# Attention heads normalised through memory instead of by transposes, and the work bank copied ahead of the exponential

**Trace summary.** How to read it: one execution, slowest core, us unless ns; L and a number is a source line. 1 busy time by engine, 2 the same in 40 slices (tenths; PEclk the granted TensorE clock), 3 DMA queues, 4 the chain that set the end, 5 groups by cost and what they waited for, 6 DMA issues and landing times. The chain is left out here.

```text
span 2855.0 us, 40653 instructions
## 1 busy us (share of the span) xinstructions
PE 2305.2 (81%) x13550; PEld 1155.7 (40%) x13550; DVE 1941.5 (68%) x4549; ACT 1534.8 (54%) x2426; POOL 912.4 (32%) x851
## 2 busy tenths in 40 slices
PE   4799999999665799999757688379859999984698
PEld 2334444443453233333246455256522333323465
DVE  5788888887545888888562444577568888864343
ACT  2477666777523477777652333255427777772122
POOL 0232223330034243544024300435416545413211
PEclk7799999999878799999988899589969999996899
DMA  7565555651145121222016100456242121204242
GB/s 242 179 189 179 179 183 175 201 173 45 60 154 176 47 66 49 59 56 68 24 71 205 59 1 1 173 207 224 102 125 68 52 63 52 63 24 149 95 148 74
DMA packets 193506, 318.32 MB, mean 111 GB/s; under 512 B 29285, under 2 KB 155272, under 8 KB 188564
## 3 DMA queue, kind: packets, MB, share of 16 engines
q1 hardware_dynamic: 177764, 266.31, 29.9%
q0 software_dynamic: 15536, 49.41, 5.1%
HBM read 164.41 MB, written 151.59 MB: 111 GB/s over the span
## 5 line engine op out<-in xcount | busy, mean ns | idle before, releaser
L1816 DVE CUSTOM_DVE_ANT_0 decay_junk<-decay_scores_q,decay_corr 128x512 bf16<-128x512 f32 x512 | 338.4, 685 | 110.2 <-PE decay_scores_q L1553 108.4
L1733 ACT ACTIVATE decay_probs<-decay_scores_k 128x512 f32<-128x512 f32 x512 | 294.4, 597 | 188.9 <-PE decay_scores_k L1572 155.0
L2426 ACT ACTIVATE latent_probs<-latent_scores,latent_escale 128x1024 f32<-128x1024 f32 x256 | 281.8, 1116 | 134.2 <-PE latent_scores L2305 133.1
L2426 ACT ACTIVATE rope_probs<-rope_scores,rope_escale 128x1024 f32<-128x1024 f32 x256 | 282.7, 1115 | 132.3 <-PE rope_scores L2305 130.8
L2503 DVE TENSOR_REDUCE rope_mx<-rope_scores 128x2 f32<-128x1024 f32 x256 | 308.6, 1222 | 58.4 <-PE rope_scores L2292 56.9
L2503 DVE TENSOR_REDUCE latent_mx<-latent_scores 128x2 f32<-128x1024 f32 x256 | 307.6, 1221 | 51.1 <-PE latent_scores L2292 50.5
L1553 PE MATMUL decay_scores_q<-decay_KS,decay_QS 96*128 96x512 bf16 x512 | 204.5, 400 | 35.7 <-DVE decay_mx L1816 23.3
L1569 PE MATMUL decay_scores_k<-decay_QS,decay_KS 99*128 99x384 bf16 (+3 forms) x512 | 156.8, 307 | 14.6 <-DMA decay_QS<-decay_mT 6.9
L2318 PE MATMUL latent_out_heads<-latent_probs,latent_Vaug 128*32 128x512 f32 x1024 | 139.7, 618 | 6.7 <-ACT latent_Osb L2417 4.1
L2318 PE MATMUL rope_out_heads<-rope_probs,rope_Vaug 128*32 128x512 f32 x1024 | 137.2, 608 | 5.9 <-ACT rope_Osb L2417 4.1
L1597 PE MATMUL decay_out_heads<-decay_probs,decay_Vaug 128*32 128x512 f32 x1024 | 139.8, 619 | 0.8 <-DVE decay_probs L1828 0.8
(11 more groups left out here) (455 smaller groups left out, 5129.7 us busy)
## 6 DMA issues: line engine op xcount, KB each, us to landing
decay_KS<-decay_parts_dram SPq DMA_DIRECT2D x64, 384.0 KB
decay_QS<-decay_parts_dram SPq DMA_DIRECT2D x64, 384.0 KB
decay_parts_dram<-decay_parts SPq DMA_DIRECT2D x56, 384.0 KB, 3.1
experts3x_w<-in_w_dram SPq DMA_DIRECT2D x16, 1024.0 KB, 11.0
weight_parts<-experts3x_w SPq DMA_DIRECT2D x8, 2048.0 KB, 7.5
experts4x_w<-weight_parts SPq DMA_DIRECT2D x8, 2048.0 KB, 8.0
decay_parts_dram<-decay_parts SPq DMA_DIRECT2D x56, 256.0 KB, 3.3
experts_xin<-dispatched SPq DMA_DIRECT2D x96, 128.0 KB
```

The source lines that it names most:

```text
L1733: act.activation(probs[:, (b * 16 + kk) % PSLOTS, h, :], psB[:, s % 2, :], ACT.Exp, scale=scale).then_inc(exp_done, 1)
L1816: dve.tensor_tensor_reduce(junk[:, a % 2, :], psA[:, A_BANK[k], :], corr[:, qt, :], 1.0, -3.0e38, ALU.mult, ALU.max, mx[:, grp % 2, qt, h: ...
L2426: act.activation(probs[:, kk % 2, 2 * (u % 2):2 * (u % 2) + 2, :], psS[:, slot_of("exp", n), :, :], ACT.Exp, scale=escale[:, 0:1]).then_in ...
```

**Starting point.**

| what | value |
|---|---|
| measured time, median of three | 2864.94 us |
| the profiled execution's own time, and its span | 2856.72 us, 2855.0 us |
| TensorE (PE) busy | 2305.2 us, 81% |
| VectorE (DVE) busy | 1941.5 us, 68% |
| ScalarE (ACT) busy | 1534.8 us, 54% |
| GpSimd (POOL) busy | 912.4 us, 32% |
| DVE maxima of rope, line 2503, x256 | 308.6 us, 1222 ns each |
| ACT exponentials of rope, line 2426, x256 | 282.7 us, 1115 ns each |
| GpSimd products 128x512 in rope, line 2127, x28 | 35.7 us, 1274 ns each |
| DMA writes of 256 KB in the decay layer, x56, median from issue to landing | 3.3 us |

**Task.**

```python
q = q * cos + rotate_half(q) * sin
k = k * cos + rotate_half(k) * sin
scores = jnp.einsum('bqhd,bkhd->bhqk', q, k) * scale
attn = jax.nn.softmax(scores, axis=-1)
out = jnp.einsum('bhqk,bkhd->bqhd', attn, v)
out = out.reshape(b, l, d)
return out @ Wo          # + b_o in latent; the layer adds this to x
```

**Modification.** The transposes `OT` and `aT` on TensorE and the DVE products on them (`normalise_heads`) go. Instead each group's sums, copied by ACT into one of two tiles, are written to memory. Of each half (two groups, eight heads) the 16 results of every head are loaded with the features on the partitions, and the totals as a tile of 128x32; DVE takes the reciprocals of that tile, they are written to memory and loaded spread over the 16 partitions of each head, and GpSimd multiplies both into `attnT`, which `Wo` reads. Reciprocals are taken at steps 25 and 9 (of the next batch), the products at steps 28 and 12. `USES` is laid out anew with 10 entries where it had 16 (latent: 8 where it had 14); `Wo` moves from steps 8 and 10 to 20 and 22. ACT copies a use of the work bank before the exponential of the following step, where it did so after it. Cut diff:

```diff
@@ -2010,18 +2010,18 @@
     RAISE = 1.0 if project_q else Q_RAISE
     KQ_TOP = 8.0 if project_q else 4.0 / Q_RAISE
 
-    USES = [(0, "k0"), (2, "q0"), (4, "OT3"), (6, "aT1"), (8, "Wo0"), (10, "Wo1"), (12, "OT0"), (14, "k1"), (16, "q1"),
-            (18, "v0"), (20, "OT1"), (22, "aT0"), (24, "v1"), (26, "xT0"), (28, "OT2"), (30, "xT1")]
+    USES = [(0, "k0"), (2, "q0"), (6, "v0"), (10, "v1"), (14, "k1"), (16, "q1"), (20, "Wo0"), (22, "Wo1"), (26, "xT0"),
+            (30, "xT1")]
     if not project_q:
         USES = [(u, name) for u, name in USES if name[0] != "q"]
-    OF_BATCH = {"xT0": 2, "xT1": 2, "k0": 1, "q0": 1, "k1": 1, "q1": 1, "v0": 1, "v1": 1, "OT0": 0, "OT1": 0, "OT2": 0,
-                "aT0": 0, "OT3": -1, "aT1": -1, "Wo0": -1, "Wo1": -1}
+    OF_BATCH = {"xT0": 2, "xT1": 2, "k0": 1, "q0": 1, "k1": 1, "q1": 1, "v0": 1, "v1": 1, "Wo0": -1,
+                "Wo1": -1}
     FIRST_USES = [("xT0", 0), ("xT1", 0)] + [(n, 0) for n in ("k0", "q0", "k1", "q1", "v0", "v1") if project_q or n[0] != "q"]
     FIRST_USES += [("xT0", 1), ("xT1", 1)]
-    END_USES = [(n, NB - 1) for n in ("OT3", "aT1", "Wo0", "Wo1")]
+    END_USES = [(n, NB - 1) for n in ("Wo0", "Wo1")]
     ROTATE_AT = [2, 4, 16, 18]
     NORMALISE_AT, PV_AT = 6, 1
-    TURNED_BY_DVE = ("OT", "Wo")
+    INVERT_AT, SCALE_AT = (25, 9), (28, 12)
 
     def uses_at(b, u):
 
...
@@ -2062,9 +2062,10 @@
         Vaug = sb("Vaug", [P, 2, 4, H, 32], F32)
         mx = sb("mx", [P, 2, 2, 2, 4], F32)
         mp, mpT = sb("mp", [P, 2, 2, 2, 8], F16), sb("mpT", [P, 2, 32], F16)
-        Osb, warm = sb("Osb", [P, S], F32), sb("warm", [P, 1], F32)
-        rec = sb("rec", [P, 4, 4, 4], F32)
-        attn, attnT = sb("attn", [P, 4, D], F32), sb("attnT", [P, 2, S], F32)
+        Osb, warm = sb("Osb", [P, 2, S], F32), sb("warm", [P, 1], F32)
+        total, rec = sb("total", [P, 32], F32), sb("rec", [P, 32], F32)
+        heads, shares = sb("heads", [P, 2, S], F32), sb("shares", [P, 2, S], F32)
+        attnT = sb("attnT", [P, 2, S], F32)
         st, mv, rst = sb("st", [P, 2, 6], F32), sb("mv", [P, 2, 2], F32), sb("rst", [P, 4, 6], F32)
         level = sb("level", [2, S], F16)
         tab = sb("tab", [P, 2, S], F32)
...
@@ -2074,6 +2075,8 @@
         if biased:
             kb, kbs, xb = sb("kb", [P, 2], F32), sb("kbs", [P, 2], F32), sb("xb", [P, D], F32)
         scr = nc.dram_tensor(f"{g['layer']}_parts_dram", [NB * 4, 48, 8 * S], F16, kind="Internal").ap()
+        headscr = nc.dram_tensor(f"{g['layer']}_heads_dram", [NB * 4, P, S], F32, kind="Internal").ap()
+        recscr = nc.dram_tensor(f"{g['layer']}_shares_dram", [NB * 2, 8, S], F32, kind="Internal").ap()
         rowscr = nc.dram_tensor(f"{g['layer']}_tops_dram", [NB * 4, 8, S], F16, kind="Internal").ap()
 
         loaded_by = {name: sem(f"{name}_loaded") for name, _ in ins["load"]}
...
@@ -2219,6 +2227,35 @@
                     sp.dma_start(QS[64 * y + 48:64 * y + 50, nb % 2, c, at:at + 2, :],
                                  rowscr[n][4 * y:4 * y + 4, :]).then_inc(rows_loaded[grp], 16)
 
+            def write_heads(nb, grp):
+
+                n = nb * 4 + grp
+                sp.wait_ge(o_taken, n + 1)
+                sp.dma_start(headscr[n], Osb[:, n % 2, :]).then_inc(heads_written[n % 2], 16)
+
+            def load_heads(nb, c):
+
+                n = nb * 2 + c
+                for i in range(2):
+                    sp.wait_ge(heads_written[i], 16 * (n + 1))
+                if n >= 2:
+                    sp.wait_ge(heads_scaled, n - 1)
+                rows = headscr[2 * n:2 * n + 2].rearrange("g (h e) t -> (g h) e t", e=32)
+                sp.dma_start(total[:, :], rows[:, 16, :].rearrange("h (j i) -> h j i", i=32)).then_inc(total_loaded, 16)
+                sp.dma_start(heads[:, c, :], rows[:, 0:16, :]).then_inc(heads_loaded[c], 16)
+
+            def write_shares(nb, c):
+
+                n = nb * 2 + c
+                sp.wait_ge(rec_done, n + 1)
+                sp.dma_start(recscr[n].rearrange("h (j i) -> (h j) i", i=32), rec[:, :]).then_inc(rec_written, 16)
+
+            def load_shares(nb, c):
+
+                n = nb * 2 + c
+                sp.wait_ge(rec_written, 16 * (n + 1))
+                sp.dma_start(shares[:, c, :], recscr[n].unsqueeze(1).to_broadcast([8, 16, S])).then_inc(shares_loaded[c], 16)
+
             for c in range(2):
                 for j in (2 * c, 2 * c + 1):
                     write_parts(0, j)
...
@@ -2231,22 +2268,39 @@
                 more = b + 1 < NB
                 write_rows(b, 1)
                 load_rows(b, 1)
+                if b:
+                    write_heads(b - 1, 3)
+                    load_heads(b - 1, 1)
                 if more:
                     write_parts(b + 1, 0)
+                    write_parts(b + 1, 1)
                 write_rows(b, 2)
-                if more:
-                    write_parts(b + 1, 1)
+                if b:
+                    write_shares(b - 1, 1)
                 load_rows(b, 2)
+                if b:
+                    load_shares(b - 1, 1)
+                write_heads(b, 0)
                 if more:
                     load_half(b + 1, 0)
                 write_rows(b, 3)
                 load_rows(b, 3)
+                write_heads(b, 1)
                 if more:
                     write_parts(b + 1, 2)
+                load_heads(b, 0)
+                if more:
                     write_parts(b + 1, 3)
                     write_rows(b + 1, 0)
                     load_half(b + 1, 1)
                     load_rows(b + 1, 0)
+                write_shares(b, 0)
+                write_heads(b, 2)
+                load_shares(b, 0)
+            write_heads(NB - 1, 3)
+            load_heads(NB - 1, 1)
+            write_shares(NB - 1, 1)
+            load_shares(NB - 1, 1)
 
         @block.tensor
         def _(pe):
...
@@ -2263,14 +2317,9 @@
                     w = wk if kind == "k" else wq
                     for c in range(2):
                         last = pe.matmul(psM[:, :], w[:, c, n * P:(n + 1) * P], xnT[:, c, :], start=(c == 0), stop=(c == 1))
-                elif kind == "OT":
-                    pe.wait_ge(o_taken, nb * 4 + (n + 1))
-                    for t in range(4):
-                        last = pe.transpose(psM[:, t * P:(t + 1) * P], Osb[:, t * P:(t + 1) * P], ident[:, :])
-                elif kind == "aT":
-                    for t in range(4):
-                        last = pe.transpose(psM[:, t * P:(t + 1) * P], attn[:, t, n * P:(n + 1) * P], ident[:, :])
                 else:
+                    if kind == "Wo":
+                        pe.wait_ge(heads_scaled, 2 * nb + 2)
                     src, w = (xnT, wv) if kind == "v" else (attnT, wo)
                     for t in range(2):
                         for c in range(2):
...
@@ -2379,13 +2428,11 @@
                     else:
                         o = "kq".index(kind)
                         ins_ = act.activation(f[:, o, :], psM[:, :], ACT.Copy, scale=kqscale[:, o:o + 1])
-                elif kind == "v":
+                else:
                     if nb > 1:
                         act.wait_ge(pv_done, (nb - 1) * 16)
                     ins_ = act.copy(Vaug[:, nb % 2, 2 * n:2 * n + 2, :, 0:16],
                                     psM[:, :].rearrange("p (t h d) -> p t h d", t=2, d=16))
-                else:
-                    ins_ = act.copy(attnT[:, n, :], psM[:, :])
                 ins_.then_inc(m_taken, 1)
 
             pending = list(range(FIRST, NB)) if late_results else []
...
@@ -2413,13 +2460,19 @@
 
             def take_heads(b, grp):
 
-                act.wait_ge(pv_done, b * 16 + (4 * grp + 4))
-                act.copy(Osb[:, :], psO[:, :]).then_inc(o_taken, 1)
+                n = b * 4 + grp
+                act.wait_ge(pv_done, 4 * n + 4)
+                if n >= 2:
+                    act.wait_ge(heads_written[n % 2], 16 * (n // 2))
+                act.copy(Osb[:, n % 2, :], psO[:, :]).then_inc(o_taken, 1)
 
             for b in range(NB):
                 for u in range(STEPS):
                     grp, kk = u // 8, b * 16 + u // 2
                     n = b * STEPS + u
+                    for name, nb in uses_at(b, u - 1) if u else uses_at(b - 1, STEPS - 1):
+                        if name[:2] != "Wo":
+                            take(name, nb)
                     if u % 2 == 0 and kk >= 2:
                         act.wait_ge(pv_done, kk - 1)
                     act.wait_ge(b_ready, n + 1)
...
@@ -2430,11 +2483,7 @@
                             take_heads(b, grp - 1)
                         elif b:
                             take_heads(b - 1, 3)
-                    for name, nb in uses_at(b, u - 1) if u else uses_at(b - 1, STEPS - 1):
-                        if name[:2] not in TURNED_BY_DVE:
-                            take(name, nb)
             take_heads(NB - 1, 3)
-            take("aT1", NB - 1)
 
         @block.vector
         def _(dve):
...
```

(46 more changed lines are left out.)

**Outcome.** The kernel now needs 1.2% more time.

The changed kernel takes 2895.91 us (median of 10 runs, 2884.19 to 2906.68) where the kernel before took 2862.22 (median of 10, 2852.17 to 2875.08): a ratio of 1.0116, with a 95% interval of 1.0092 to 1.0139. It is slower by about 34 us, and lies outside the range on record. The profiled executions span 2899.8 and 2855.0 us.

A forecast was written before the change was run, and what follows sets the result against it. The prediction took rope and latent to be bound by TensorE, closely followed by DVE. It summed -30 us (loops), +16 (tails) and +5 (early copies) to about -9, so 2856 us, with a range from 2836 to 2876.

The forecast's parts named there:

- TensorE bounds the loops: Rope and latent loops: TensorE bound, DVE close behind; freed pairs give back 0.3 us, rope 0.4, together 30 us.
- DVE's 2.44 us of maxima: Pairs without a turn: two maxima at 1.22 us on DVE keep them from falling by the whole 0.66 us.
- The tails cost 8 us more per layer, 16 in all: Last batch of each layer: nothing hides the memory path, so 8 us more per layer, 16 in all.
- the 11.5 of the forecast: Layer's end, heads' copy to output product: two writes, two loads, reciprocal and 1.27 us product take about 11.5 us, now 3.5.
- The early copy of the work bank costs 5 us: Some 50 pairs a layer: copying ahead delays exp and maximum by 0.1 to 0.2 us; 5 us after banks freed early.
- Writes and loads inside the loop have many steps of slack: Inside the loops: the added four writes, four loads, two reciprocals and two GpSimd products all have many steps of slack.
- The way to the slower side that was named: DVE sets freed pairs, giving back 0.1 us only; late exps cost fully, tails unpaid: about 2876 us; chance of slower 0.21.

**Why the prediction was wrong.**

The forecast was a gain of 9 us: 30 us back from the loops, 16 us lost in the tails, 5 us lost by the early copies. Measured were 34 us lost. A loop is the stretch from a layer's first exponential to its last, a tail what follows up to the end of the layer. A batch has 32 steps in 16 pairs, and each pair has room for one use of the work bank; a turn is such a use for a transpose. Step by step:

**"TensorE bounds the loops, and a pair freed of its transposing turn gives back 0.3 to 0.4 us, together 30 us": wrong, and the largest miss.** TensorE was busy 58.8 of 61 us in rope before, but that isn't a bound. With the six turns a batch simply left out of the kernel before, and nothing in their place, the rope loop takes 444.6 us where it took 444.4, and the latent one 440.8 where it took 439.0. The timelines show why, in a rope pair with a turn and no product: TensorE works in order, and it comes to the maxima's scores, and the one of three PSUM slots that they need is still read by the running exponential (1.11 us). The turn of 0.66 us lay just ahead of that point, in a wait: from the exponential's start to the next pair's scores it is 2.49 us with the turn and 2.49 without, with 0.84 us of waiting for ACT in the turn's place. The forecast bounded the freed pair by DVE's 2.44 us of maxima, which is another chain; the one that ends last in this pair goes through the exponential, the maxima's scores, the value sums (about 1 us, in order on TensorE) and the next scores. The new order gave single pairs of 2.35 and 2.45 us, as hoped, and took it back in the pairs with a 2 us product behind them: an empty pair and a product take 2.45 + 4.53 us with the early copy and 2.61 + 4.37 with the late one, both 6.98.

**"The tails cost 8 us more per layer, 16 in all": right in kind, 5.7 us too small, and the largest part of the loss.** From the last exponential to the end of the layer it is 23.3 us in rope where it was 12.3, and 22.9 in latent where it was 12.2: 21.7 us. From the last copy to the output product it takes 12.6 to 12.9 us, near the 11.5 of the forecast, but not for its reasons: two loads and a reciprocal had some 4.9 us in that sum and no row behind them, and took 6.1; the 256 KB write had 3.3 and took 2.0, the small one 2 and took 2.5; the copy itself, 0.6 us, was left out. Missing was TensorE's clock: after some 12.6 us without work the first product took 3.57 to 3.75 us in place of 1.99, at 1.2 GHz, which is 1.6 to 1.8 us in each layer. With only the way of the last half through memory left out of the changed kernel, it takes 2862.75 us in place of 2895.91.

**"The early copy of the work bank costs 5 us": it costs nothing.** With the copy alone moved ahead of the exponential, in the kernel before, it took 2859.24 us (ratio 0.9990, 0.9969 to 1.0010); with the copy alone moved back, in the changed kernel, 2898.03. In the changed kernel the late exponential only moves 0.16 us from one pair to the next.

**"Writes and loads inside the loop have many steps of slack": nearly so in rope, not in latent.** The new transfers themselves have it. But the load of the next batch's first half of queries stands behind them in SyncE's queue, and TensorE waits for it: in rope 2.9 us in all, in latent 9.6 us over six batches, up to 2.5 us at a time. Rope's loop is 446.7 us with the memory path and 446.4 without. Latent's is 454.7 and 440.1 in the profiled executions, and four kernels with the path in the loop had 446.7 to 454.7, so the size isn't firm. What lengthens it is TensorE's clock: it was at 1.2 GHz for 49.5 us of that loop with the path and for 22.3 without, which at half speed makes, as an estimate, 13.6 of the 14.6 us. The idle gap comes first: each of the seven stretches at the lower clock in the six middle batches follows, or begins at the end of, a gap of 1.6 to 2.5 us. Two of the gaps are waits for the load, five are waits for DVE's maxima. With the load moved ahead the wait went and the kernel still took 2904.64 us: latent's loop was 7 us shorter and rope's 5 us longer, since DVE fell behind at the output products. So the wait isn't a cost of its own. Why some gaps of 1.5 to 1.7 us bring the lower clock and others don't stays open.

**The way to the slower side that was named** (freed pairs give back 0.1 us only because DVE sets them, the late exponentials cost their full share, and the tails aren't paid, 2876 us) had the sign right, but neither reason: the freed pairs were held by the exponential's slot and gave back nothing, and the late exponentials cost nothing. It also had nothing for the lower clock in the tails and in latent's loop; the result is 20 us above it.

**Main cause of the measured outcome.** The way of the heads through memory costs 36 us (2895.91 us with it, 2859.48 with it alone left out), of which the unhidden ends of the two layers are 29 us (23.3 + 22.9 less 8.6 + 8.5). The rest lies mostly in the latent loop, which is 14.6 us longer in the profiled executions and has TensorE at 1.2 GHz for 49.5 us in place of 22.3; the profiled execution of the changed kernel was 5.6 us above its median. The work that it took off TensorE and DVE was worth nothing in the loops: 444.4 us in rope with the turns, 444.6 without them. Without the turns the two tails are 7.3 us shorter, which is all that leaving them out can give.

The tail is a chain of four transfers, and nothing lies over them. In latent the 256 KB write was issued at 2605.71 and the load that waits for it at 2607.75, 2.04 us later; the small write of the reciprocals at 2610.23 and its load at 2612.70, 2.47 us. From the load of the totals to DVE's reciprocal it was 2.10 us, from the load of the shares to GpSimd's product 3.57. The Trainium skill, "DMA: Bandwidth & Descriptors", section "Anatomy of one DMA — SWDGE (gpsimd) path", gives a transfer that GpSimd issues a fixed cost of about 2.0 us, most of it the receipt for the last byte. The transfers here are issued by SyncE, another path; three of the four times are near that figure and none is below it.

**What to carry to other kernels.**

Before work is taken off an engine that looks full, leave it out and measure: if the loop stays as it is, the work lay in a wait that another chain sets, and a cheaper replacement can gain nothing in that loop. Busy for 96% of a stretch isn't proof that an engine sets the pace; here the chain ran from a buffer's release through the engine that works in order. And a round trip through memory that hides in a loop has to be priced at the loop's end as well, link by link, with the first product behind it at the lower clock (here 3.57 us in place of 1.99).

**What the runs showed of the hardware.**

**Turns that cost no time went with a clock that stayed up.** In the latent layer, which has fewer products than rope, the kernel with the turns left out idles at one place of the batch, waiting for DVE, and then runs at half the clock. Its timeline:

```profile
2262.82 0.38 PE L2293 MATMUL latent_scores<-latent_KS,latent_QS 48*128 48x512 f16 x2
2265.27 0.39 PE L2306 MATMUL latent_scores<-latent_QS,latent_KS 50*128 50x512 f16 x2 [2.07 <-DVE latent_mx L2503]
...
2266.81 0.61 PE L2306 MATMUL latent_scores<-latent_QS,latent_KS 50*128 50x512 f16 x2
...
2267.77 3.18 PE L2266 MATMUL latent_work<-latent_xnT,latent_wk 128*128 128x512 f32 x4
```

and the kernel before at the same place:

```profile
2264.76 0.66 PE L2269 MATMUL latent_work<-ident_sb,latent_Osb 128*128 128x128 f32 x4
2266.81 0.39 PE L2305 MATMUL latent_scores<-latent_QS,latent_KS 50*128 50x512 f16 x2 [1.40 <-DVE latent_mx L2503]
...
2268.89 1.98 PE L2265 MATMUL latent_work<-latent_xnT,latent_wk 128*128 128x512 f32 x4
```

With the turn TensorE idled 1.40 us and the clock stayed at 2.4 GHz; without it 2.07 us, the clock fell to 1.2 GHz, and the product took 3.18 us in place of 1.98. It happened in four of the eight batches, and the pair took 5.6 us in place of 3.99 each time. In two others TensorE idled as long at this place, 2.03 and 2.07 us, and the clock stayed, so the length of the gap alone doesn't decide it.

**A tiny DVE operation can last until a GpSimd product ends.** The changed kernel's timeline:

```profile
2322.21 1.26 POOL L2664 TENSOR_TENSOR latent_attnT<-latent_heads,latent_shares 128x512 f32<-128x512 f32 x1 [13.36 <-issue]
...
2322.52 0.98 DVE L2561 TENSOR_SCALAR latent_mp<-latent_mx 128x16 f16<-128x16 f32 x1
```

The DVE operation, 0.16 us elsewhere, ended at 2323.50, GpSimd's at 2323.47. The Trainium skill, "SBUF — State Buffer", section "Who interferes with whom", says that DVE and GpSimd share one pair of ports by an exclusive lock, which copies and tensor_scalar operations may take, and that the one that comes second is held up until the first has finished. These rows agree. Each product that the change puts on GpSimd adds a place where this can happen, but it needs none of them: in the changed kernel without its memory path, five batches of latent have a copy of 128x4 on DVE that lasts 1.26 or 1.27 us beside a GpSimd product of the rotation, and TensorE then idles 1.98 us for the maxima.
